# Half of a weight butterfly moved from VectorE to GpSimd

## The chip, the cores and the metric

One Trainium2 chip, eight cores. Each core runs the same program on one of the eight sequences of the batch (4096 rows of 1024, float32). No data goes between the cores. The metric is the device time of one execution in microseconds, that of the slowest core. The names of the engines are those of the profile: PE is TensorE's matmuls (PEld its weight loads), DVE is VectorE, ACT is ScalarE, POOL is GpSimd, SP is SyncE, which issues the DMAs.

## The reference

The reference is one layer of three steps, each on the layer norm of the running sum x:

```python
x = x + 0.5 * ffn(layernorm(x))
x = x + attn(layernorm(x), Wq)
x = x + 0.5 * ffn(layernorm(x))

# ffn: y = real(ifft(fft(x) @ w)) + bias, w complex 1024x1024 with some 1% of its entries kept
# attn: 16 heads of 64, q = x @ Wq, k = v = x; tril(q k^T) v, no softmax
```

The ffn is linear in x, so the two Fourier transforms and the complex weight w can be folded into one real matrix M of 1024x1024. The kernel does that on the chip, once at its start, and uses M for both ffn steps.

## The kernel before

**Two parts.** For some 100 us each core builds its weights: M from w and a table of cosines and sines, then the query weights. After that the 32 groups of 128 rows run through the three steps, two groups at a time, in a loop written out by hand for every engine. Each engine has its own list of instructions, and semaphores order them. The main part is PE's: its matmuls come nearly without a gap.

**Split float16.** Matmuls are done in float16 on split operands. A weight becomes a coarse float16 plane, written by ACT with a scale (`wMX`, line 853), and a rest, written by DVE from the float32 value and that plane (`wMY`, line 1124). The same holds for the activations: pU by ACT, pV by DVE (`ve_rest`, line 933). PE multiplies both pairs and adds.

**The stages around the change.** M comes from two butterflies over the result of two transforms on PE. The outer loop is `for at in range(4)`; I call a pass of it a stage, 0 to 3. In a stage:

- PE has finished four banks of PSUM (semaphore `m_v`). ACT copies one half of them to SBUF (`vc`, line 841).
- DVE forms the first butterfly from PSUM and `vc` into `vt` (lines 1107 and 1108, semaphore `m_vt`, two counts a stage).
- DVE forms the second butterfly from the two halves of `vt` into `mst[at % 2]`: the sum (line 1115) and then the difference (line 1117), semaphore `m_mf`, two counts a stage.
- For each half of `mst`, n = 0 and 1, ACT writes 1024 columns of `wMX` (semaphore `m_mx`) and DVE 1024 columns of `wMY` (`m_my`).

All of these instructions work on 128 partitions and 1024 elements; vt, mst and vc are float32 in SBUF. vt is one buffer and mst two. Ahead of stage at + 2 the semaphores `m_mx` and `m_my` of stage at are waited for, since they free the buffer of mst.

**Around the stages.** In stages 1 and 2 ACT also squares parts of the query weights (`sc_qsum`, line 810), whose DMA it waits for. Behind stage 2, DVE reduces the norm of the query weights (line 1130) and writes pV of group 0 (`ve_rest(ve, 1, 0)`). Before stage 3 ACT writes pU of groups 0 and 1, in between `vc` and `wMX`. In stage 3 DVE writes pV of group 1 between the first and the second butterfly.

PE transposes group 0 behind its last transform, waits until pU and pV of group 0 have been read from PSUM (`pe_t_read`), transposes group 1, and then runs the ffn matmuls of the first two groups (`pe_first`, line 440). It takes the blocks 0, 4, 1, 5, 2, 6, which come from stages 0 to 2, for both groups, and only then the blocks 3 and 7, which come from stage 3.

Behind stage 3 DVE runs three `wQY` (line 1011), the residual addition of group 0 (`ve_ffn`, line 952), which waits for PE and for that group's bias (`m_b`), then a further `wQY`, the residual addition of group 1, and so on.

**POOL's list.** Small instructions for the norms (`gp_rstd`) and the scales of M (`gp_scales(gp, 0, 0.5)`), then two bias additions on R of the first two groups (`gp_bias`, line 343, 128x1024 float32, both inputs in SBUF), which wait for `m_my` of 2 and 4, that is for the end of stages 0 and 1; then the scales of the query weights, four memsets of sU and sV, and the main part's list.

Of the kernel before, what the change touches and what calls it, by code (L numbers as in the profile page):

```python
# [12 lines left out]
ALU = mybir.AluOpType  # L13
# [11 lines left out]
QK = 1.0 / 512.0  # L25
# [17 lines left out]
def build_program():  # L43
# [15 lines left out]
    with contextlib.ExitStack() as S0:  # L59
# [9 lines left out]
        def sem(name):  # L69
            return E0(nc.semaphore(name))  # L70
# [21 lines left out]
        m_vc = sem("m_vc")  # L92
        m_vt = sem("m_vt")
        m_mf = sem("m_mf")
        m_mx = sem("m_mx")
        m_my = sem("m_my")
        m_nm = sem("m_nm")
# [98 lines left out]
        with contextlib.ExitStack() as S1:  # L196
            vt = S1.enter_context(nc.sbuf_tensor("vt", [128, 2048], F32))
# [111 lines left out]
        def gp_scales(gp, m, undo):  # L309
# [11 lines left out]
            gp.tensor_scalar(sc_(m, 4), sc_(m, 1), undo / WS, None,  # L321
                             op0=ALU.mult).then_inc(m_sc[m], 1)

        def gp_rstd(gp, k, g):
            gp.wait_ge(m_mv[k], g + 1)
            if g >= 2:

                gp.wait_ge(m_n[k], g - 1)
            r2 = rstd[k][g % 2]
            if k == 1:  # L330
                gp.tensor_scalar(r2[:, 0:1], mv[k][g % 2][:, 1:2], EPS, None,
                                 op0=ALU.add).then_inc(m_ve[k], 1)
            else:
                vs2 = VS * VS if k == 2 else 1.0
                gp.tensor_scalar(r2[:, 0:1], mv[k][g % 2][:, 3:4], 1.0 / D / vs2, EPS / vs2,  # L335
                                 op0=ALU.mult, op1=ALU.add).then_inc(m_ve[k], 1)
            gp.wait_ge(m_ve[k], g + 1)
            gp.tensor_tensor(r2[:, 1:2], r2[:, 0:1], sexp[:, 0:1], op=ALU.pow).then_inc(m_rs[k], 1)  # L338
# [6 lines left out]
        @block.gpsimd  # L345
        def _(gp):
            gp.memset(s_ones[:, :], 1.0).then_inc(m_ones, 1)
            gp.memset(sexp[:, 0:1], -0.5).then_inc(m_exp, 1)
            gp.memset(sexp[:, 1:2], 0.5).then_inc(m_exp, 1)
            gp.wait_ge(m_exp, 2)  # L350
            gp_rstd(gp, 1, 0)
            gp_rstd(gp, 1, 1)
            gp_scales(gp, 0, 0.5)
            gp.wait_ge(m_bh, 1)
            gp.wait_ge(m_my, 2)
            gp_bias(gp, 1, 0)
            gp.wait_ge(m_my, 4)
            gp_bias(gp, 1, 1)
            gp_scales(gp, 1, 1.0 / QK)
            gp.wait_ge(m_v, 4)  # L360
            for j in range(2):
                gp.memset(sU[j][:, :], 0.0).then_inc(m_sz, 1)
                gp.memset(sV[j][:, :], 0.0).then_inc(m_sz, 1)
            gp_rstd(gp, 2, 0)
            for P in range(NP):
                a, b, a1, b1, a2, b2 = [2 * P - 2 + i for i in range(6)]
                gp_rstd(gp, 2, b1)
                if P < NP - 1:
                    gp_rstd(gp, 1, a2)
                if P:  # L370
                    gp.wait_ge(m_n[2], b1 + 1)
                    gp_bias(gp, 3, b)
                if P < NP - 1:
                    gp_rstd(gp, 1, b2)
                    gp.wait_ge(m_n[1], b2 + 1)
                    gp_bias(gp, 1, a2)
                    gp_bias(gp, 1, b2)
                gp_rstd(gp, 3, a1)
                if P < NP - 1:
                    gp_rstd(gp, 2, a2)  # L380
                    gp.wait_ge(m_n[2], a2 + 1)
                gp_bias(gp, 3, a1)
                gp_rstd(gp, 3, b1)
            gp_bias(gp, 3, NG - 1)
# [429 lines left out]
        def _(se):  # L814
# [21 lines left out]
            for at in range(4):  # L836
                se.wait_ge(m_v, at + 1)
                if at:
                    se.wait_ge(m_vt, 2 * at)
                b0 = 2048 * (at % 2)  # L840
                se.copy(vc[:, :], ps_all[:, b0 + 1024:b0 + 2048]).then_inc(m_vc, 1)
                if at in (1, 2):
                    se.wait_ge(m_dq[1], 64)
                    sc_qsum(se, 2 + 2 * at)
                    sc_qsum(se, 3 + 2 * at)
                if at == 3:
                    sc_round(se, 1, 0)
                    sc_round(se, 1, 1)
                se.wait_ge(m_sc[0], 6)
                for n in range(2):  # L850
                    ab = at + 4 * n
                    se.wait_ge(m_mf, 2 * at + n + 1)
                    se.activation(wMX[:, 1024 * ab:1024 * (ab + 1)],
                                  mst[at % 2][:, 1024 * n:1024 * (n + 1)],
                                  AF.Copy, scale=sc_(0, 2)).then_inc(m_mx, 1)
# [217 lines left out]
        def _(ve):  # L1073
# [24 lines left out]
            for at in range(4):  # L1098
                b0 = 2048 * (at % 2)
                v3 = ps_all[:, b0:b0 + 1024].rearrange("p (x c) -> p x c", x=2)  # L1100
                c3 = vc[:, :].rearrange("p (x c) -> p x c", x=2)
                t4 = vt[:, :].rearrange("p (x s c) -> p x s c", x=2, s=2)
                m2 = mst[at % 2]
                ve.wait_ge(m_vc, at + 1)
                if at:
                    ve.wait_ge(m_mf, 2 * at)
                ve.tensor_tensor(t4[:, :, 0, :], v3, c3, op=ALU.add).then_inc(m_vt, 1)
                ve.tensor_tensor(t4[:, :, 1, :], v3, c3, op=ALU.subtract).then_inc(m_vt, 1)
                if at == 3:
                    ve_rest(ve, 1, 1)  # L1110
                ve.wait_ge(m_vt, 2 * at + 2)
                if at >= 2:
                    ve.wait_ge(m_mx, 2 * at - 2)
                    ve.wait_ge(m_my, 2 * at - 2)
                ve.tensor_tensor(m2[:, 0:1024], vt[:, 0:1024], vt[:, 1024:2048],
                                 op=ALU.add).then_inc(m_mf, 1)
                ve.tensor_tensor(m2[:, 1024:2048], vt[:, 0:1024], vt[:, 1024:2048],
                                 op=ALU.subtract).then_inc(m_mf, 1)
                for n in range(2):
                    ab = at + 4 * n  # L1120
                    ve.wait_ge(m_sc[0], 6)
                    ve.wait_ge(m_mf, 2 * at + n + 1)
                    ve.wait_ge(m_mx, 2 * at + n + 1)
                    ve.scalar_tensor_tensor(wMY[:, 1024 * ab:1024 * (ab + 1)],
                                            m2[:, 1024 * n:1024 * (n + 1)], sc_(0, 3),
                                            wMX[:, 1024 * ab:1024 * (ab + 1)],
                                            op0=ALU.mult, op1=ALU.subtract).then_inc(m_my, 1)
                if at == 2:
                    ve.wait_ge(m_nm, 2)
                    ve.tensor_reduce(snv[:, 1:2], ps_A[0][:, 0:8], axis=AX.X,  # L1130
                                     op=ALU.add).then_inc(m_nv, 1)
                    ve_rest(ve, 1, 0)
# [156 lines left out]
```

## Time and profile before

| | us |
|---|---|
| median of 3 runs (1003.59 to 1004.97) | 1003.94 |
| the profiled execution | 1001.72 |
| span of its slowest core (core 6) | 999.8 |
| span of the other cores | 994.9 to 999.4 |
| PE busy in the span | 944.1 (94%) |
| DVE busy | 711.8 (71%) |
| ACT busy | 419.8 (42%) |
| POOL busy | 234.9 (23%) |

All rows are of core 6 unless another is named. Times in a timeline are microseconds from the start of the core's span: start, length, engine, line, operation, written tile, read tiles, count; in brackets the idle time of the engine before it and what ended it. One execution was profiled, so its own time and not the median belongs to the rows; it lies 1.9 us above its slowest span.

### The profile page before, as it was taken

The numbers are of one execution on the slowest core, as the hardware profiler recorded it, in microseconds if no ns is written. First come the engines' busy times: TensorE is split into PE (matmuls) and PEld (weight loads), VectorE is DVE, ScalarE is ACT, GpSimd is POOL, SyncE is SP. The second block draws the span as 40 slices with busy tenths as digits, with TensorE's granted clock in tenths as the row PEclk, the third lists the DMA queues.
The fourth block names the chain that finished last, engine by engine and source line by source line (L and its number), as shares of the span: only waits on it lengthen the run. The fifth ranks groups of instructions, "written<-read, shape, count | busy, mean of one in ns | idle before, by whom it ended". The sixth has DMA issues, their size and how long they took to land.

```text
span 999.8 us, 23088 instructions; the slowest of 8 cores (994.9 to 999.8 us)
## 1 busy us (share of the span) xinstructions
PE 944.1 (94%) x8660; PEld 639.1 (64%) x8660; DVE 711.8 (71%) x884; ACT 419.8 (42%) x614; POOL 234.9 (23%) x279
## 2 busy tenths in 40 slices
PE   1897699999999999999999999999999999999997
PEld 1685375757667576767576665757675666757574
DVE  5978868686777758586767777585857686775654
ACT  2665635252534335352525344352525343442522
POOL 0014023213130413232131403132221314031302
PEclk9998799999999999999999999999999999999999
DMA  9652200202020110102020101101020201000001
GB/s 274 216 163 90 85 2 2 85 2 85 2 79 9 43 43 23 64 2 86 2 85 2 71 16 43 43 23 64 2 86 2 85 3 65 22 23 23 1 23 64
DMA packets 14988, 52.46 MB, mean 52 GB/s; under 512 B 1569, under 2 KB 1825, under 8 KB 14881
## 3 DMA queue, kind: packets, MB, share of 16 engines
q1 hardware_dynamic: 14882, 51.00, 15.0%
q8 instruction: 72, 1.18, 0.5%
q14 instruction: 34, 0.28, 0.1%
HBM read 34.22 MB, written 16.78 MB: 51 GB/s over the span
## 4 chain that ended last, share of the span: by engine, by line
PE 84%; DVE 5%; issue 4%; ACT 4%; DMA 2%; SPq 0%; DVEq 0%; ACTq 0%; POOL 0%; POOLq 0%
PE ps_A L410 38%; PE ps_A L452 11%; PE ps_A L455 11%; PE ps_T L390 9%; PE ps_T L471 3%; PE ps_B L504 3%; PE ps_B L515 3%; PE ps_S L487 2%; PE ps_A L440 1%; DVE qY L961 1%; DMA tst<-tab 1%; ACT qX L738 1%; PE ps_all L538 1%; DMA wqA<-wq 1%; PE ps_all L540 1%
## 5 line engine op out<-in xcount | busy, mean ns | idle before, releaser
L410 PE MATMUL ps_A<-wMX,pU 128*128 128x512 f16 x976 | 226.0, 379 | 1.3 <-ACT pU L729 1.3
L410 PE MATMUL ps_A<-wMY,pV 128*128 128x512 f16 x976 | 226.2, 379 | 0.0
L343 POOL TENSOR_TENSOR R<-R,sbias 128x1024 f32<-128x1024 f32 x64 | 150.2, 2357 | 53.6 <-DVE nA L913 21.2
L410 PEld LDWEIGHTS ps_A<-wMX,pU 128*128 128x128 f16 x976 | 91.8, 98 | 101.2 <-issue 1.5
L410 PEld LDWEIGHTS ps_A<-wMY,pV 128*128 128x128 f16 x976 | 93.0, 98 | 98.7
L747 ACT ACTIVATE sX<-sM 128x1024 f16<-128x1024 f32 x64 | 67.6, 1057 | 191.2 <-DVE sM L974 140.3
L452 PE MATMUL ps_A<-qU,wQX 128*128 128x256 f16 x1024 | 134.6, 275 | 4.1 <-DVE qV L928 4.1
L961 DVE SCALAR_TENSOR_TENSOR qY<-ps_A,qX 128x512 f16<-128x512 f32 x64 | 44.3, 692 | 129.8 <-ACT qX L738 129.8
L335 POOL TENSOR_SCALAR rstd<-mv 128x1 f32<-128x1 f32 x64 | 12.3, 192 | 519.4 <-ACT sqj L775 519.3
L455 PE MATMUL ps_A<-qV,wQY 128*128 128x256 f16 x1024 | 133.6, 274 | 0.0
L452 PEld LDWEIGHTS ps_A<-qU,wQX 128*128 128x128 f16 x1024 | 98.1, 98 | 22.7 <-issue 4.9
L455 PEld LDWEIGHTS ps_A<-qV,wQY 128*128 128x128 f16 x1024 | 100.6, 98 | 12.1
L729 ACT ACTIVATE pU<-ps_T 128x1024 f16<-128x1024 f32 x64 | 65.5, 1023 | 93.2 <-PE ps_T L390 93.2
L933 DVE SCALAR_TENSOR_TENSOR pV<-pU,ps_T 128x1024 f16<-128x1024 f16 x64 | 78.1, 1221 | 21.5 <-ACT pU L729 21.5
L738 ACT ACTIVATE qX<-ps_A 128x512 f16<-128x512 f32 x64 | 37.6, 587 | 124.8 <-PE ps_A L455 124.8
L974 DVE TENSOR_TENSOR sM<-ps_T,smask 128x1024 f32<-128x1024 f32 x64 | 78.1, 1220 | 16.1 <-PE ps_T L471 16.1
L983 DVE SCALAR_TENSOR_TENSOR sY<-sX,sM 128x1024 f16<-128x1024 f16 x64 | 78.0, 1219 | 4.8 <-ACT sX L747 4.8
L775 ACT ACTIVATE sqj<-R,mv 128x1024 f32<-128x1024 f32 x64 | 73.5, 1149 | 6.7 <-ACT sqj L772 0.7
L390 PE MATMUL ps_T<-sid,nA 128*128 128x128 f32 x512 | 67.9, 276 | 5.2 <-DVE pV L933 5.1
L390 PEld LDWEIGHTS ps_T<-sid,nA 128*128 128x128 f32 x512 | 58.7, 143 | 11.7 <-issue 5.8
L718 ACT ACTIVATE qU<-ps_T 128x1024 f16<-128x1024 f32 x32 | 32.7, 1023 | 73.8 <-PE ps_T L390 73.8
L338 POOL TENSOR_TENSOR rstd<-rstd,sexp 128x1 f32<-128x1 f32 x96 | 57.0, 594 | 15.1 <-POOL rstd L335 0.9
(106 smaller groups left out, 1363.9 us busy)
## 6 DMA issues: line engine op xcount, KB each, us to landing
R<-x SPq DMA_DIRECT2D x32, 512.0 KB, 3.5
out<-R SPq DMA_DIRECT2D x31, 512.0 KB, 2.6
wqA<-wq SPq DMA_DIRECT2D x8, 512.0 KB, 7.0
wst<-wra SPq DMA_DIRECT2D x4, 512.0 KB, 10.5
wst<-wrb SPq DMA_DIRECT2D x4, 512.0 KB, 11.8
wst<-wia SPq DMA_DIRECT2D x4, 512.0 KB, 12.5
wst<-wib SPq DMA_DIRECT2D x4, 512.0 KB, 14.3
tst<-tab SPq DMA_DIRECT2D x2, 1024.0 KB, 14.3
```

Of the source, the lines that this page charges most:

```text
L338: gp.tensor_tensor(r2[:, 1:2], r2[:, 0:1], sexp[:, 0:1], op=ALU.pow).then_inc(m_rs[k], 1)
L343: gp.tensor_tensor(r[:, :], r[:, :], sbias[:, :], op=ALU.add).then_inc(m_b[k], 1)
L390: last = pe.matmul(ps_T[:, 128 * i:128 * (i + 1)], src[:, 128 * i:128 * (i + 1)], sid[:, :], is_transpose=True, start=(i % 4 == 0), stop=( ...
L410: last = pe.matmul(ps_A[a][:, 512 * h:512 * (h + 1)], plane[:, 128 * kb:128 * (kb + 1)], w[:, 1024 * kb + 512 * h:1024 * kb + 512 * (h + 1 ...
L452: pe.matmul(slot, tile128(wQX, kb, ob), qU[:, 256 * kb:256 * (kb + 1)], start=(kb == 0), stop=False)
L455: last = pe.matmul(slot, tile128(wQY, kb, ob), qV[:, 256 * kb:256 * (kb + 1)], start=False, stop=(kb == 7))
L729: se.activation(pU[i % 3][:, :], ps_T[:, :], AF.Copy, scale=1.0 / SPH).then_inc(m_pu[k], 1)
L747: se.activation(sX[g % 2][:, 1024 * w:1024 * (w + 1)], sM[n % 2][:, :], AF.Copy, scale=VA / VS).then_inc(m_ax, 1)
L775: se.activation(sqj[:, :], R[g % NSLOT][:, :], AF.Square, bias=m[:, 2:3], accum_out=m[:, 3:4]).then_inc(m_mv[k], 1)
L933: ve.scalar_tensor_tensor(pV[i][:, :], pU[i][:, :], 1.0 - SPH, ps_T[:, :], op0=ALU.mult, op1=ALU.add).then_inc(m_pv[k], 1)
L974: ve.tensor_tensor(sM[n % 2][:, :].rearrange("p (h q) -> p h q", q=128), src[:, :].rearrange("p (h q) -> p h q", q=128), smask[:, :].unsqu ...
L983: ve.scalar_tensor_tensor(sY[g % 2][:, 1024 * w:1024 * (w + 1)], sX[g % 2][:, 1024 * w:1024 * (w + 1)], -VS * VA, sM[n % 2][:, :], op0=ALU ...
```

## The change

The difference of the second butterfly is done on POOL for all four stages, on a semaphore of its own, `m_md`. DVE keeps the sum, and `m_mf` now counts one a stage. ACT and DVE wait for `m_mf` ahead of half 0 and for `m_md` ahead of half 1, and DVE waits for both before it writes vt again. On POOL, `gp_diff` waits for both halves of vt, and from stage 2 on for the buffer of mst. The two bias additions go behind the fourth difference and lose their waits for `m_my`; the scales of the query weights stand between the third and the fourth difference. PE's and SP's lists are unchanged.

```diff
+        def gp_diff(gp, at):
+            gp.wait_ge(m_vt, 2 * at + 2)
+            if at >= 2:
+                gp.wait_ge(m_mx, 2 * at - 2)
+                gp.wait_ge(m_my, 2 * at - 2)
+            gp.tensor_tensor(mst[at % 2][:, 1024:2048], vt[:, 0:1024], vt[:, 1024:2048],
+                             op=ALU.subtract).then_inc(m_md, 1)
+
...
             gp_scales(gp, 0, 0.5)
+            gp_diff(gp, 0)
+            gp_diff(gp, 1)
+            gp_diff(gp, 2)
+            gp_scales(gp, 1, 1.0 / QK)
+            gp_diff(gp, 3)
             gp.wait_ge(m_bh, 1)
-            gp.wait_ge(m_my, 2)
             gp_bias(gp, 1, 0)
-            gp.wait_ge(m_my, 4)
             gp_bias(gp, 1, 1)
-            gp_scales(gp, 1, 1.0 / QK)
...
-                    se.wait_ge(m_mf, 2 * at + n + 1)
+                    se.wait_ge((m_mf, m_md)[n], at + 1)
...
                 if at:
-                    ve.wait_ge(m_mf, 2 * at)
+                    ve.wait_ge(m_mf, at)
+                    ve.wait_ge(m_md, at)
...
                 ve.tensor_tensor(m2[:, 0:1024], vt[:, 0:1024], vt[:, 1024:2048],
                                  op=ALU.add).then_inc(m_mf, 1)
-                ve.tensor_tensor(m2[:, 1024:2048], vt[:, 0:1024], vt[:, 1024:2048],
-                                 op=ALU.subtract).then_inc(m_mf, 1)
...
-                    ve.wait_ge(m_mf, 2 * at + n + 1)
+                    ve.wait_ge((m_mf, m_md)[n], at + 1)
```

## Rows read from the trace of the kernel before

**Rows 1.** The page, busy time, share and instructions of each engine.

```profile
PE 944.1 (94%) x8660; PEld 639.1 (64%) x8660; DVE 711.8 (71%) x884; ACT 419.8 (42%) x614; POOL 234.9 (23%) x279
```

**Rows 2.** Chain of waits, 60 to 200 us: start, length, what.

```profile
70.34 1.24 DVE mst L1115
...
91.58 1.23 DVE pV L933
93.05 1.94 PE ps_T L390 x8
94.99 13.52 PE ps_A L440 x56
```

**Rows 3.** Timeline of DVE, 50 to 165 us: start, length, instruction, idle before it.

```profile
64.65 0.82 DVE L913 TENSOR_SCALAR nA<-R,mv,rstd 128x1024 f32<-128x1024 f32 x1
...
67.88 1.23 DVE L1107 TENSOR_TENSOR vt<-ps_all,vc 128x1024 f32<-128x1024 f32 x1 [0.70 <-ACT vc L841]
69.03 1.22 DVE L1108 TENSOR_TENSOR vt<-ps_all,vc 128x1024 f32<-128x1024 f32 x1
70.34 1.23 DVE L1115 TENSOR_TENSOR mst<-vt 128x1024 f32<-128x1024 f32 x1
71.49 1.22 DVE L1117 TENSOR_TENSOR mst<-vt 128x1024 f32<-128x1024 f32 x1
72.93 2.48 DVE L1124 SCALAR_TENSOR_TENSOR wMY<-mst,scal,wMX 128x1024 f16<-128x1024 f32 x2 [0.22 <-ACT wMX L853]
75.32 1.22 DVE L1107 TENSOR_TENSOR vt<-ps_all,vc 128x1024 f32<-128x1024 f32 x1
...
77.78 1.34 DVE L1115 TENSOR_TENSOR mst<-vt 128x1024 f32<-128x1024 f32 x1
...
83.45 1.22 DVE L1107 TENSOR_TENSOR vt<-ps_all,vc 128x1024 f32<-128x1024 f32 x1
84.59 1.21 DVE L1108 TENSOR_TENSOR vt<-ps_all,vc 128x1024 f32<-128x1024 f32 x1
86.04 1.23 DVE L1115 TENSOR_TENSOR mst<-vt 128x1024 f32<-128x1024 f32 x1 [0.24 <-DVE vt L1108]
...
91.01 0.16 DVE L1130 TENSOR_REDUCE snv<-ps_A 128x1 f32<-128x8 f32 x1
...
108.61 1.28 DVE L952 SCALAR_TENSOR_TENSOR R<-ps_A,scal,R 128x1024 f32<-128x1024 f32 x1 [2.61 <-PE ps_A L440]
...
114.14 1.28 DVE L1011 SCALAR_TENSOR_TENSOR wQY<-wqB,scal,wQX 128x1024 f16<-128x1024 f32 x1
```

**Rows 4.** Timeline of ACT, 50 to 101 us.

```profile
71.66 2.29 ACT L853 ACTIVATE wMX<-mst,scal 128x1024 f16<-128x1024 f32 x2 [3.88 <-DVE mst L1115]
...
77.52 1.06 ACT L810 ACTIVATE junk<-wqA 128x1024 f32<-128x1024 f32 x1 [2.67 <-DMA wqA<-wq]
```

**Rows 5.** Timeline of DVE on core 5, 65 to 100 us.

```profile
74.75 1.22 DVE L1107 TENSOR_TENSOR vt<-ps_all,vc 128x1024 f32<-128x1024 f32 x1
...
82.28 1.22 DVE L1107 TENSOR_TENSOR vt<-ps_all,vc 128x1024 f32<-128x1024 f32 x1
```

**Rows 6.** Timeline of POOL, 50 to 175 us.

```profile
63.38 0.22 POOL L331 TENSOR_SCALAR rstd<-mv 128x1 f32<-128x1 f32 x1 [62.05 <-DVE mv L905]
...
64.85 0.70 POOL L331 TENSOR_SCALAR rstd<-mv 128x1 f32<-128x1 f32 x1 [0.54 <-DVE mv L905]
...
75.62 2.41 POOL L343 TENSOR_TENSOR R<-R,sbias 128x1024 f32<-128x1024 f32 x1 [6.51 <-DVE wMY L1124]
83.74 2.42 POOL L343 TENSOR_TENSOR R<-R,sbias 128x1024 f32<-128x1024 f32 x1 [5.71 <-DVE wMY L1124]
...
115.20 0.27 POOL L335 TENSOR_SCALAR rstd<-mv 128x1 f32<-128x1 f32 x1 [2.61 <-ACT sqj L775]
```

**Rows 7.** Cores: span and mean granted TensorE clock.

```profile
core 5: 999.2 us, clock 0.986
```

**Rows 8.** Busy time by stretch: PE, PEld, DVE, ACT, POOL, granted PE clock, DMA.

```profile
93.00:95.00 2.00, 1.95 (x9) 1.85 (x10) 2.00 (x2) 0.00 (x0) 1.92 (x5) 0.50 0.96 334
```

More of the change, by code:

```diff
@@ L94, in build_program @@
         m_mf = sem("m_mf")
+        m_md = sem("m_md")
         m_mx = sem("m_mx")
```

## The prediction

> **What bounds the kernel now.** I read the busy table first: PE is busy 94% of the span, DVE 71%, POOL 23% [rows 1]. So almost everything that delays PE's start into the main part comes out again at the end, and POOL has room by the average. The question is then which wait sets the weight transform. The chain of waits, in order of time, gives it: through the stages it alternates between DVE (`vt`, the sum in `mst` at 70.34) and ACT (`wMX`), then goes through pV of the first group at 91.58, eight transposes at 93.05, and from 94.99 on it is PE's 56 matmuls of the first pair, 13.52 us [rows 2]. PE had been idle before 93.05: those transposes wait for pV, which DVE executes only behind the whole of stage 2. A delay of stages 0 to 2 is therefore a delay of PE, one to one.
>
> The timelines of DVE, ACT and POOL show a stage from inside (stage 0). vt is whole at 69.03 + 1.22 = 70.25; the sum runs 70.34 to 71.57; the difference follows at 71.49; ACT starts wMX of half 0 at 71.66, straight behind the sum; DVE can't start wMY of half 0 before 72.93, 1.27 after that ACT start; two wMY take until 75.32, where stage 1 begins, 1.20 each [rows 3, 4]. The reader is to see that DVE executes the difference in the 1.36 us between the sum's end and 72.93, in which it would else wait for ACT. Stage lengths are 7.44 (67.88 to 75.32), 8.13 (75.32 to 83.45) and 7.56 (83.45 to 91.01) [rows 3]. Stage 1 is longer on this core since ACT waited 2.67 us for the query weights [rows 4]; on core 5, which has no such wait, it is 82.28 - 74.75 = 7.53 [rows 5].
>
> **What is removed: four differences of 1.22 us on DVE.** Worth about nothing in stages 0 to 2: the path there is sum, ACT half 0, wMY 0, wMY 1, and the difference lies in a hole of 1.36 us. In stage 3 DVE is idle for 2.61 us before the residual addition of group 0 anyway, which waits for PE [rows 3]. Two small gains are real: POOL's bias additions at 75.62 and 83.74 [rows 6] leave the middle of the stages. The first one brushed stage 1's sum, which took 1.34 instead of 1.23 [rows 3]: 0.11 us at most.
>
> **What the new POOL difference costs.** The nearest row is the bias addition, the same kind of instruction on the same shape: 2.41 and 2.42 us [rows 6], twice DVE's 1.22. Its inputs, vt and vt, lie in SBUF, as those of DVE's sum (vt, vt) and of wMY (mst, wMX) do. Whether the two engines can read together decides the case. The rows bear on it like this:
> - POOL's small rstd instruction beside DVE's nA (64.65 to 65.47): 0.70 instead of 0.22, and it ended at 65.55, 0.08 after nA [rows 3, 6]. POOL was held to the end of DVE's instruction, with 0.14 of its own time already spent under cover.
> - POOL's rstd at 115.20, 0.27 long, ended at 115.47, beside DVE's wQY (wqB and wQX, two SBUF inputs) that ended at 114.14 + 1.28 = 115.42 [rows 3, 6]. Held again, by the very kind of instruction in question.
> - The reverse: stage 1's sum started 0.25 before POOL's bias ended (75.62 + 2.41 = 78.03) and ended at 79.12, 1.09 after it; a full sum takes 1.23 [rows 3, 6].
> I take it that they exclude each other. The bounds: no contention at all (rival 1), or full exclusion with POOL first (rival 2). If they shared the port by halves instead, the two works would still add up, and the difference would end at the same moment; so only "contend or not" has a price.
>
> The Trainium skill (page "SBUF — State Buffer", section "Who interferes with whom") says in effect that a VectorE instruction with two SBUF inputs contends with a GpSimd instruction that reads SBUF, that the later one blocks fully, and that the order of issue decides which. By that rule the sum is the one below, and with the order reversed it is rival 2. The held rows above agree; no row has two long instructions of this kind side by side.
>
> **A stage, DVE first.** Both engines wait for vt. DVE's sum starts 0.09 after vt; POOL's bias started 0.21 after the wMY it waited for (72.93 + 2.48 = 75.41 to 75.62) [rows 3, 6]. So DVE gets in first by some 0.1 us and POOL is held. From the stage's start: vt whole 2.37; sum's start 0.09; sum 1.23; difference 2.41 - 0.14 = 2.27; signal to ACT 0.10 (estimate: 0.09 from DVE to ACT, 71.57 to 71.66); ACT half 1 to wMY 1, 1.27; wMY 1 to the next stage 1.20. Sum 8.53 against 7.44: +1.09. wMY 0 is held by POOL from 72.93 to 73.8, ends about 75.0 and so hides before wMY 1 at 75.2.
>
> - Stage 0: 75.32 becomes 76.41, +1.09.
> - Stage 1: 76.41 + 8.53 = 84.94 instead of 83.45, so +1.49 in all on core 6, whose ACT wait swallows 0.6. On core 5 it is +1.00 for the stage, 2.09 in all.
> - Stage 2: its sum starts 0.24 after vt already before (83.45 + 1.13 + 1.22 = 85.80 to 86.04), so 8.68 against 7.56: +1.12. The `wMX` half 1, `vc` and pU behind it on ACT add 0.1.
> So pV of group 0 and PE's transposes come 2.7 later on core 6 and 3.3 on core 5. Core 6 spans 999.8 and core 5 999.2 [rows 7]: both end near 1002.5. PE waits longer in between, but it came back from that wait at a granted clock of 0.50 already [rows 8], the 1.2 GHz level, so I add nothing for the clock.
>
> **Stage 3 and the biases.** The biases now come behind difference 3, in the middle of DVE's sum, two wMY and three wQY. Difference 3 can start when vt is whole, before the sum, since DVE does pV of group 1 in between, and it holds the sum by perhaps 0.2. Bias 0 (2.27) then fits between sum and wMY 0 but for 2.27 - 1.36 = 0.9; bias 1 between the two wMY costs up to another 2.3, less some 0.2 of start under cover. That is 3.1 to 3.2 for DVE, against the 2.61 of idle time before the residual addition, which PE sets [rows 3]. What sticks out is 0.5; if POOL is kept out behind wMY 0 it is nothing. I take 0.3. PE itself needs the last wMY only for the blocks 3 and 7, the last 8 of the 56 matmuls, at 108.51 - 8 x 0.24 = 106.6 before, some 109.3 after [rows 2]; wMY is whole near 108.2.
>
> **Costed at nothing.** `gp_scales` of the query weights stays behind stage 2's reduction, as before, and ACT wants it only after stage 3. The memsets of sU and sV move behind the biases; their first use is in the attention part, far behind. PE's statistics matmul and first transposes wait for stage 2's vt, now at 87.3: they run in PE's wait before 93.05, at no cost unless they came later than pV of group 0. The extra semaphore wait per stage on DVE stands ahead of an instruction whose data come from ACT. SP's loads wait for PE's and ACT's counts of before; only the query weights' tail (`m_qx`, `m_qy`) shifts with the rest.
>
> **Sum.** +2.7 (stages 0 to 2) and +0.3 (stage 3): +3.0. The profiled execution took 1001.72, its span 999.8, with 1.9 around it: it becomes 1004.7. The median shown is 2.2 above that execution, 1003.94; with +3.0 it is 1006.9.
>
> **Rivals.**
> 1. *No contention* (ends on the other side: not slower). Then difference 0 runs 70.46 to 72.87, ACT half 1 starts at 72.97 instead of 72.8 (71.66 + 2.29/2), and wMY 1 is 0.1 late; stage 1 saves its brushed 0.11; stage 2 gets 0.1. Together within 0.3: 1004.0. It decides at wMY 0: if that starts 1.27 behind ACT's half 0 with POOL's difference in flight, this is it. For it: POOL's bias ran 2.41 beside DVE's L1107 and L1108 without slowing them, but these read only one operand from SBUF. Against it: the held rows above.
> 2. *POOL first.* If POOL takes the port ahead of the sum, the stage is 2.37 + 0.14 + 2.41 + 1.10 + 0.09 + 1.27 + 1.20 + 1.20 = 9.78, +2.34; three times that, less the 0.7 that core 6's ACT wait covers, plus 0.3: +6.6, 1010.5. For it: the margin of some 0.1 us is thin, and stage 2's sum gets away 0.24 behind vt. Against it: POOL has the same two extra waits in front of it there, and needs 0.14 before it reads.
> 3. *Biases in a row.* If both biases run ahead of stage 3's sum, DVE loses 4.5 + 0.2 there, 2.1 more than its idle time covers, and the last wMY comes after PE wants it: 1008.7.
> 4. *A real gain*: DVE's freed time moves something on the path up. I find nothing but the brushed 0.11, below what can be told.
>
> **How the numbers follow.** Forecast 1006.9 (its own range 1005.6 to 1008.0, from which core is slowest and how much stage 3 shows): 0.62. Rival 1: 0.14. Rival 2: 0.12. Rival 3: 0.09. Rival 4: 0.03. A change of 0.2%, 2.0 us, is about what can be told from none, so slower begins at 1005.95. Some 0.08 of the forecast's 0.62 falls under it: slower 0.54 + 0.12 + 0.09 = 0.75, same 0.08 + 0.13 = 0.21, faster 0.04. For 8 in 10 the range reaches to rival 1 and most of rival 2's side: 1004.0 to 1010.0.
>
> **What would show it.** Right: POOL's `mst` difference lasts about 3.3 us (70.46 to 73.8) as recorded, wMY 0 is lengthened or starts at the difference's end, stages 0 and 2 are 8.5 to 8.7 long, and pV of group 0 starts near 94.3 on core 6. The step on the order is wrong if stage sums last 3 us or start 2.4 late; the step on contention if the difference lasts 2.4 and wMY 0 starts 1.3 behind ACT. Stage 3 is wrong if DVE's idle time before the residual addition of group 0 is still over 1 us. The forecast as a whole falls if stages 0 to 2 together are under 1 us longer than before.

## The result

The changed kernel takes 1006.00 us (median of 21 runs), the kernel before beside it 1003.59 (21 runs). The ratio is 1.0024, with a 95% interval of 1.0017 to 1.0031: 1.7 to 3.1 us slower. On another chip, in the run "again" below, the same kernel came out at a ratio of 1.0036 (1.0023 to 1.0049). The forecast of +3.0 us lies in both intervals. A ratio here compares only those executions in which no core was held back by a lower granted clock throughout, while a median is over all of them, so the two can differ by some 0.1%.

**The page of the changed kernel**, its busy table (as [rows 1] of before). POOL has gained 14.8 us of recorded time, although the four differences need only 4 x 2.35 = 9.4; the rest is time in which its instructions are held. DVE, which lost four instructions of 1.22 us, is as busy as before (711.8, now 712.2):

```profile
PE 945.3 (94%) x8660; PEld 640.1 (64%) x8660; DVE 712.2 (71%) x880; ACT 420.0 (42%) x614; POOL 249.7 (25%) x283
```

**Timeline of DVE in the changed kernel, core 0**, which answers [rows 3]; the line numbers are those of the changed file (L1120 is vt, L1127 the sum, L1134 wMY, L944 pV, L1022 wQY, L963 the residual addition):

```profile
70.87 1.21 DVE L1120 TENSOR_TENSOR vt<-ps_all,vc 128x1024 f32<-128x1024 f32 x1
72.19 1.23 DVE L1127 TENSOR_TENSOR mst<-vt 128x1024 f32<-128x1024 f32 x1
74.77 1.99 DVE L1134 SCALAR_TENSOR_TENSOR wMY<-mst,scal,wMX 128x1024 f16<-128x1024 f32 x1 [1.36 <-ACT wMX L864]
77.04 1.29 DVE L1134 SCALAR_TENSOR_TENSOR wMY<-mst,scal,wMX 128x1024 f16<-128x1024 f32 x1 [0.28 <-ACT wMX L864]
...
95.92 1.22 DVE L944 SCALAR_TENSOR_TENSOR pV<-pU,ps_T 128x1024 f16<-128x1024 f16 x1 [0.47 <-ACT pU L740]
...
100.57 1.22 DVE L944 SCALAR_TENSOR_TENSOR pV<-pU,ps_T 128x1024 f16<-128x1024 f16 x1 [1.16 <-ACT pU L740]
101.71 1.40 DVE L1127 TENSOR_TENSOR mst<-vt 128x1024 f32<-128x1024 f32 x1
104.47 5.24 DVE L1134 SCALAR_TENSOR_TENSOR wMY<-mst,scal,wMX 128x1024 f16<-128x1024 f32 x2 [1.36 <-ACT wMX L864]
109.63 3.67 DVE L1022 SCALAR_TENSOR_TENSOR wQY<-wqA,scal,wQX 128x1024 f16<-128x1024 f32 x3
113.22 1.27 DVE L963 SCALAR_TENSOR_TENSOR R<-ps_A,scal,R 128x1024 f32<-128x1024 f32 x1
```

**Timeline of POOL, the same core**, which answers [rows 6] (L330 is the difference, L352 the biases):

```profile
72.24 3.44 POOL L330 TENSOR_TENSOR mst<-vt 128x1024 f32<-128x1024 f32 x1 [2.26 <-DVE vt L1120]
...
89.35 3.40 POOL L330 TENSOR_TENSOR mst<-vt 128x1024 f32<-128x1024 f32 x1 [5.17 <-DVE vt L1120]
...
99.68 2.35 POOL L330 TENSOR_TENSOR mst<-vt 128x1024 f32<-128x1024 f32 x1 [1.76 <-DVE vt L1120]
101.99 6.63 POOL L352 TENSOR_TENSOR R<-R,sbias 128x1024 f32<-128x1024 f32 x2
```

Read the two side by side. In stage 0 the sum runs 72.19 to 73.42 at its usual length. POOL's difference is recorded from 72.24 to 75.68, 3.44 long: it ends 2.26 behind the sum's end, so it did its work after the sum. In stage 3 the difference starts at 99.68, while DVE waits for pU of group 1; it then runs beside pV (from 100.57), which has one operand in PSUM, and lasts 2.35. Back to stage 0: wMY of half 0, which starts at 74.77, lasts 1.99 and ends at 76.76, 1.08 behind POOL's end. Each of the two was held by the other once in a stage.

**Timeline of ACT, the same core** (L864 is wMX), which answers [rows 4]. Half 0 follows the sum as before; half 1 now waits 1.11 us for POOL, and this wait is where the stage grows:

```profile
73.51 1.15 ACT L864 ACTIVATE wMX<-mst,scal 128x1024 f16<-128x1024 f32 x1 [3.88 <-DVE mst L1127]
75.77 1.15 ACT L864 ACTIVATE wMX<-mst,scal 128x1024 f16<-128x1024 f32 x1 [1.11 <-POOL mst L330]
```

**Chain of waits, the same core** (start, length, what), which answers [rows 2]. POOL's difference has taken the place of DVE's sum in it, and in stage 3, where the chain of before ran through PE's 56 matmuls, POOL's biases stand on this core:

```profile
72.24 3.45 POOL mst L330
75.77 1.16 ACT wMX L864
...
101.99 6.64 POOL R L352 x2
```

One table for all eight cores, worked out from DVE's timelines: a stage's length is the distance between the starts of the first vt instruction of two stages (for stage 2 to the reduction), then the distance from pV of group 0 to the residual addition of group 0, and DVE's idle time ahead of the latter. Means over the cores, us:

| kernel | stage 0 | stage 1 | stage 2 | pV to residual | idle ahead |
|---|---|---|---|---|---|
| before | 7.44 | 7.83 | 7.56 | 16.52 | 2.26 |
| changed | 8.50 | 8.48 | 8.56 | 17.33 | 0.00 |
| changed, "again" | 8.49 | 8.48 | 8.59 | 17.77 | 0.41 |

Stages 0 to 2 are 2.7 us longer together on average (25.54 against 22.83). In stage 1 before, a wait for the query weights made three cores longer than the others' 7.5 (7.71, 8.13 and 9.16); the changed stage hides that wait, and all cores are within 0.02 of each other.

**Stage 3, who sets the residual addition.** The last matmuls of group 0 are the four ahead of this row of PE, changed kernel, core 0:

```profile
111.84 1.03 PE L451 MATMUL ps_A<-wMX,pU 128*128 128x512 f16 x4
```

In the kernel before, the residual addition starts 0.26 or 0.27 us behind the start of that row on all eight cores: it waits for PE alone. In the changed kernel the distance is 1.38, 0.27, 0.27, 0.57, 0.86, 1.30, 0.27 and 1.45 on cores 0 to 7. So DVE comes up to 1.2 us behind PE there, 0.5 on average, and most on cores 7 and 0, which have the longest spans; on cores 1, 2 and 6 the two come together.

The profiled execution's slowest span grew by more, from 999.8 to 1005.1. It adds up as follows from core 6 before to core 0 after: the start of stage 0, +1.85 (67.88 to 69.73, ahead of everything changed; ACT waits 3.64 us for the query weights there, 2.65 before); stages 0 to 2, +2.44; pU's order, +0.05; pV to residual addition, +0.27; the rest, +0.69. The first is no work of the change, and it is part of why the medians differ by less. Of the last that is not shown: from the residual addition to the end it takes 891.9 to 892.1 us on cores 0, 5 and 7 of the changed kernel, where DVE comes more than 1 us behind PE, and 890.8 to 891.3 on its other cores and on all cores of before.

### The profile page after: what moved, and what is told of

It is laid out like the page before. It is cut to its first block, busy times and chain, and to the rows that moved or that the text cites. A ratio compares the mean times of both kernels' runs of the same rounds, so it can differ in the third digit from the quotient of the medians.

```text
span 1005.1 us, 23097 instructions; the slowest of 8 cores (1001.2 to 1005.1 us)
## 1 busy us (share of the span) xinstructions
PE 945.3 (94%) x8660; PEld 640.1 (64%) x8660; DVE 712.2 (71%) x880; ACT 420.0 (42%) x614; POOL 249.7 (25%) x283
## 4 chain that ended last, share of the span: by engine, by line
PE 80%; DVE 6%; issue 4%; DMA 4%; ACT 3%; POOL 2%; SPq 0%; DVEq 0%; ACTq 0%; POOLq 0%
PE ps_A L421 38%; PE ps_A L463 11%; PE ps_A L466 11%; PE ps_T L401 8%; PE ps_T L482 3%; PE ps_B L515 3%; PE ps_B L526 3%; DMA wst<-wib 3%; PE ps_S L498 2%; DVE qY L972 1%; ACT qX L749 1%; POOL mst L330 1%; DMA wqA<-wq 1%; PE ps_A L437 1%; POOL R L352 1%
## 5 line engine op out<-in xcount | busy, mean ns | idle before, releaser
L352 POOL TENSOR_TENSOR R<-R,sbias 128x1024 f32<-128x1024 f32 x64 | 152.0, 2386 | 42.3 <-DVE nA L924 22.1
L944 DVE SCALAR_TENSOR_TENSOR pV<-pU,ps_T 128x1024 f16<-128x1024 f16 x64 | 78.1, 1220 | 22.5 <-ACT pU L740 22.5
```

The lines of the kernel that those rows point to most:

```text
L352: gp.tensor_tensor(r[:, :], r[:, :], sbias[:, :], op=ALU.add).then_inc(m_b[k], 1)
L944: ve.scalar_tensor_tensor(pV[i][:, :], pU[i][:, :], 1.0 - SPH, ps_T[:, :], op0=ALU.mult, op1=ALU.add).then_inc(m_pv[k], 1)
```

## The experiments

The theory (A): POOL's difference and DVE's instructions with two SBUF inputs exclude each other; that, and nothing else, lengthens the stages. The main rival (B): POOL is simply the slower engine, and half 1 waits for it anyway.

### again

No edit; the changed kernel on the chip of the next three.

> The changed kernel itself, for a comparison on the chip of the next three. Theory A (GpSimd's difference and VectorE's instructions with two SBUF inputs exclude each other): stages 0 and 2 last 8.5 us, the difference 3.4, wMY half 0 is stretched to some 2.0, the time is 2 to 3 us over the kernel before. Theory B (no exclusion, GpSimd is only the slower engine): the same total, since both have to give what was measured.

Measured: 1006.09 us, ratio 1.0036 (1.0023 to 1.0049). Theory A expected 2 to 3 us, and 3.6 lies over that, with 2.3 at the lower end of the interval; both theories allowed the same total. The stages are 8.49, 8.48 and 8.59, the difference 3.40 to 3.45 in stages 0 to 2 on all cores. What differs is stage 3: DVE still has idle time ahead of the residual addition on seven of eight cores, 0.21 to 0.79 us. PE set the end there: on core 0 its last matmuls took 1.22 us for four, at a granted clock of 0.81, where they took 1.03 at 1.00 in the changed kernel's first profile. The kernel before shows the same 1.22 on several cores of before_again, so it is not the change's doing.

### sum_psum: the collision taken away, the rest kept

```diff
+                one = ps_all[:, b0:b0 + 1024] if at < 3 else vt[:, 0:1024]
-                ve.tensor_tensor(m2[:, 0:1024], vt[:, 0:1024], vt[:, 1024:2048],
+                ve.tensor_tensor(m2[:, 0:1024], one, vt[:, 1024:2048],
...
-                    pe.wait_ge(m_vt, 2 * (at - 1))
+                    pe.wait_ge(m_mf, at - 1)
...
-            pe.wait_ge(m_vt, 6)
+            pe.wait_ge(m_mf, 3)
```

(PE waits for the sum, since the sum now reads the bank that PE writes next.)

> In stages 0 to 2 VectorE's sum takes its first operand straight from PSUM and not from vt (same shape and length of the instruction, wrong values for M), so it has one SBUF input only. GpSimd's difference is untouched. Theory A: nothing holds the difference, it lasts 2.35 to 2.41, is through before wMY half 0 wants to start, wMY is 1.28 long again and stages 0 and 2 are back at 7.5 (from 8.5); 2 us less than the changed kernel, within 1 us of the kernel before (stage 3 is unchanged and still costs VectorE its idle time). Theory B: the difference still comes as late as before, the stages stay at 8.5 and the time at +2.4.

Measured: 1002.88 us against 1002.82 of before, ratio 1.0003 (0.9994 to 1.0012). Stages 7.45, 7.70, 7.57. Timelines of DVE and POOL in sum_psum, core 3:

```profile
70.98 1.23 DVE L1128 TENSOR_TENSOR mst<-ps_all,vt 128x1024 f32<-128x1024 f32 x1
73.57 2.50 DVE L1135 SCALAR_TENSOR_TENSOR wMY<-mst,scal,wMX 128x1024 f16<-128x1024 f32 x2 [1.36 <-ACT wMX L864]
...
71.03 2.40 POOL L330 TENSOR_TENSOR mst<-vt 128x1024 f32<-128x1024 f32 x1 [1.11 <-DVE vt L1120]
```

The same two instructions, started at the same distance, now run side by side: the sum 1.23, the difference 2.40. It is through at 73.43, 0.14 ahead of wMY of half 0, so nothing is held, and the stage is 7.46 long. All that the change lost in stages 0 to 2 came from one operand's place. B, which expected 8.5, is out. Against "again", the changed kernel on the same chip, the median is 3.2 us less and stages 0 to 2 are 2.8 us shorter together. The result is also not faster than before: DVE's freed 1.22 us a stage bought nothing.

Stage 3 was left as in the changed kernel, and it still has its price. Timelines of DVE and PE in sum_psum, core 4:

```profile
107.27 1.27 DVE L963 SCALAR_TENSOR_TENSOR R<-ps_A,scal,R 128x1024 f32<-128x1024 f32 x1
...
92.35 2.75 PE L451 MATMUL ps_A<-wMX,pU 128*128 128x512 f16 x12
...
103.91 1.02 PE L451 MATMUL ps_A<-wMX,pU 128*128 128x512 f16 x4 [1.03 <-DVE wMY L1135]
```

PE is at full speed here from the start and then waits 1.03 us for the last wMY, and pV to the residual addition takes 17.30 us with no idle time on DVE. On all eight cores that distance is 17.29 to 17.31: it is the length of DVE's own chain once the biases are in it.

### no_difference: what freeing DVE could give at most

```diff
-                ve.tensor_tensor(m2[:, 1024:2048], vt[:, 0:1024], vt[:, 1024:2048],
-                                 op=ALU.subtract).then_inc(m_mf, 1)
...
-                                  mst[at % 2][:, 1024 * n:1024 * (n + 1)],
+                                  mst[at % 2][:, 0:1024],
```

(and the same operand in wMY, with the counts of m_mf halved; on the kernel before)

> The kernel before with the difference left out altogether: both halves of M's planes are made from the sum (wrong values for M), nothing on GpSimd in its place. It bounds what freeing VectorE can give. If the difference lies in the hole between sum and wMY half 0, as forecast, the stages stay at 7.4 to 7.5 and the time is within 0.3 us of before; VectorE is then idle 1.36 before wMY half 0. If VectorE's work and not the chain sets the stage, each stage is 1.1 shorter and the time some 3 us less.

Measured: 1002.04 us (before, on that chip: 1003.26), ratio 0.9993 (0.9984 to 1.0002); stages 7.44, 7.81, 7.57. Timeline of DVE in no_difference, core 3:

```profile
70.31 1.23 DVE L1115 TENSOR_TENSOR mst<-vt 128x1024 f32<-128x1024 f32 x1
72.90 2.48 DVE L1122 SCALAR_TENSOR_TENSOR wMY<-mst,scal,wMX 128x1024 f16<-128x1024 f32 x2 [1.36 <-ACT wMX L853]
```

wMY of half 0 starts 2.59 behind the sum's start, as it does with the difference in between (70.34 to 72.93 in [rows 3]). The hole that the difference filled is 1.36 us of waiting for ACT. Leaving the work out altogether gains nothing that can be told, so moving it could gain no more than that interval leaves, 1.6 us.

### write_only: which use of SBUF collides

```diff
-            gp.tensor_tensor(mst[at % 2][:, 1024:2048], vt[:, 0:1024], vt[:, 1024:2048],
-                             op=ALU.subtract).then_inc(m_md, 1)
+            for q in range(3):
+                gp.memset(mst[at % 2][:, 1024:2048], 0.5).then_inc((m_mz, m_mz, m_md)[q], 1)
+                if q < 2:
+                    gp.wait_ge(m_mz, 2 * at + q + 1)
```

> In place of the difference GpSimd writes a constant into that half of mst three times, one after the other (wrong values for M): it writes SBUF and reads nothing, for about as long. If it is GpSimd's reading that collides with VectorE's second input, sum (1.23) and wMY half 0 (1.28) keep their lengths while GpSimd writes, and the three memsets take their own time of 3 us or so. If any use of SBUF by GpSimd collides, the first memset is held to the sum's end (some 1.1 longer than the others) and wMY half 0 is stretched as in the changed kernel.

A single execution, 1004.37 us; the median of before on that chip is 1003.26. Timelines of DVE and POOL in write_only, core 1:

```profile
70.94 1.23 DVE L1130 TENSOR_TENSOR mst<-vt 128x1024 f32<-128x1024 f32 x1
73.53 1.28 DVE L1137 SCALAR_TENSOR_TENSOR wMY<-mst,scal,wMX 128x1024 f16<-128x1024 f32 x1 [1.36 <-ACT wMX L867]
...
70.96 3.10 POOL L332 MEMSET mst<- 128x1024 f32 x3 [0.84 <-DVE vt L1123]
```

POOL writes from 70.96 to 74.06, all through the sum and into wMY of half 0, and both keep their full speed: 1.23 and 1.28. So POOL's writing does not collide with a second SBUF input of DVE; its reading does, being what the difference has and the memsets lack (besides the arithmetic, which no run takes apart). The stages are 8.13, 8.12 and 8.23, longer than 7.5 because half 1 is ready later: ACT starts on it at 74.15, 1.89 behind half 0.

### pool_first: the order turned round

```diff
+                ve.wait_ge(m_md, at + 1)
                 ve.tensor_tensor(m2[:, 0:1024], vt[:, 0:1024], vt[:, 1024:2048],
                                  op=ALU.add).then_inc(m_mf, 1)
```

> The changed kernel with one more wait: VectorE's sum waits until GpSimd's difference is through. It prices rival 2, GpSimd first. By the forecast's sum a stage is 9.7 to 9.8 us (8.5 in the changed kernel), the difference lasts 2.35 to 2.41 since nothing holds it, wMY half 0 is 1.28 long; stages 0 to 2 are 3.7 longer together than in the changed kernel, the time 3.5 to 4 us over it. If full blocking is wrong and the two only share, the changed kernel already lost as much and this one is within 1 us of it.

Measured: 1011.21 us, ratio 1.0080 (1.0061 to 1.0099), some 8 us over before and 5 over the changed kernel as measured on two other chips. More was lost than the 3.5 to 4 us expected: stages 9.98, 9.96, 10.04, together 4.4 us longer than in the changed kernel. Timelines of DVE and POOL in pool_first, core 4:

```profile
73.53 1.23 DVE L1128 TENSOR_TENSOR mst<-vt 128x1024 f32<-128x1024 f32 x1 [2.63 <-POOL mst L330]
76.11 2.48 DVE L1135 SCALAR_TENSOR_TENSOR wMY<-mst,scal,wMX 128x1024 f16<-128x1024 f32 x2 [1.36 <-ACT wMX L864]
...
71.04 2.38 POOL L330 TENSOR_TENSOR mst<-vt 128x1024 f32<-128x1024 f32 x1 [1.34 <-DVE vt L1120]
...
105.19 3.28 DVE L1128 TENSOR_TENSOR mst<-vt 128x1024 f32<-128x1024 f32 x1 [0.34 <-POOL mst L330]
...
105.04 5.65 POOL L352 TENSOR_TENSOR R<-R,sbias 128x1024 f32<-128x1024 f32 x2
```

The sum's start is 73.53 - 73.42 = 0.11 behind POOL's end, and the whole of POOL's 2.4 us stands in the path. The stage is 0.2 longer than rival 2's 9.78, since a wait passes before the sum is sent off, where a merely blocked sum would have had its start behind it. With the wait the order costs 1.5 us a stage, by rival 2's sum it would be 1.3. What decides it is a small distance: in the changed kernel the sum started 0.05, 0.04 and 0.03 us ahead of POOL's record in stages 0, 1 and 2 on core 0, and 0.02 to 0.05 ahead of it in all 48 stages of the two profiles.

The last two rows, of stage 3, show the reverse order without a wait between the two. POOL's first bias got in 0.15 us ahead of the sum, and the sum is recorded at 3.28 us in place of 1.23, 3.28 or 3.29 on all eight cores. It ends at 108.47, 1.08 behind the end of that bias (105.04 + 2.35 = 107.39). So DVE's instruction is held over a whole one of POOL's, as POOL's is over DVE's.

### biases_back and biases_alone: stage 3

```diff
             gp_diff(gp, 0)
+            gp.wait_ge(m_bh, 1)
+            gp.wait_ge(m_my, 2)
+            gp_bias(gp, 1, 0)
             gp_diff(gp, 1)
+            gp.wait_ge(m_my, 4)
+            gp_bias(gp, 1, 1)
             gp_diff(gp, 2)
             gp_scales(gp, 1, 1.0 / QK)
             gp_diff(gp, 3)
-            gp.wait_ge(m_bh, 1)
-            gp_bias(gp, 1, 0)
-            gp_bias(gp, 1, 1)
```

> The four differences on GpSimd as in the change, but the two bias additions back where they were, behind the ends of stages 0 and 1. Theory A with VectorE first: the bias in stage 1 and 2 ends some 0.2 us after vt is whole and holds the sum by 0.1, so stages 1 and 2 are 8.5 to 8.7; in stage 3 VectorE is held by some 0.2 alone and its idle time before the residual addition of group 0 is back at 1 us or more (0.0 in the changed kernel). Time 0.3 to 0.8 us below the changed kernel. Rival (order): behind the bias GpSimd takes the difference at once, ahead of VectorE's sum; stages 1 and 2 are then 9.7 and the time is 2 us over the changed kernel.

Measured: 1006.29 us, ratio 1.0037 (1.0024 to 1.0050), no less than "again". Stages 8.49, 8.57, 8.58. The order rival is wrong: with the difference right behind the bias in POOL's list, a sum that is already waiting goes first. Timelines of DVE and POOL in biases_back, core 5 (L1129 is the sum, L352 the bias):

```profile
79.35 1.31 DVE L1129 TENSOR_TENSOR mst<-vt 128x1024 f32<-128x1024 f32 x1
...
111.51 1.28 DVE L965 SCALAR_TENSOR_TENSOR R<-ps_A,scal,R 128x1024 f32<-128x1024 f32 x1 [2.24 <-PE ps_A L453]
...
77.19 2.39 POOL L352 TENSOR_TENSOR R<-R,sbias 128x1024 f32<-128x1024 f32 x1 [2.85 <-DVE wMY L1136]
79.53 3.39 POOL L330 TENSOR_TENSOR mst<-vt 128x1024 f32<-128x1024 f32 x1
```

DVE's idle time in stage 3 is back at 2.47 on average, and the time did not fall by the 0.3 to 0.8 us expected. On this chip PE's matmuls set the end already in "again", on seven of eight cores, so the biases took idle time there. The run was not made on the chip of the result, where DVE comes behind PE on five cores.

biases_alone is the other half: the kernel before, differences on DVE, only the biases moved.

```diff
             gp_scales(gp, 0, 0.5)
+            gp_scales(gp, 1, 1.0 / QK)
             gp.wait_ge(m_bh, 1)
-            gp.wait_ge(m_my, 2)
+            gp.wait_ge(m_mf, 7)
             gp_bias(gp, 1, 0)
-            gp.wait_ge(m_my, 4)
             gp_bias(gp, 1, 1)
-            gp_scales(gp, 1, 1.0 / QK)
```

> The kernel before with all differences on VectorE; only the two bias additions go to stage 3, behind its sum, as in the change. Theory A: stages 0 to 2 as before less the brushed 0.1; in stage 3 the biases hold the difference and both wMY, the idle 2 to 3 us of VectorE before the residual addition of group 0 are used up, and 0 to 1 us sticks out: within 1 us of the kernel before. Theory B: the biases run beside VectorE, its idle time stays over 2 us, the time equals that before.

Measured: 1004.14 us (before, on that chip: 1002.82), ratio 1.0020 (1.0004 to 1.0037); stages 7.44, 7.99, 7.56; DVE's idle time 0.00 on all cores. Timelines of DVE and POOL in biases_alone, core 3:

```profile
101.25 6.39 DVE L1123 SCALAR_TENSOR_TENSOR wMY<-mst,scal,wMX 128x1024 f16<-128x1024 f32 x2 [0.22 <-ACT wMX L852]
...
100.10 6.45 POOL L343 TENSOR_TENSOR R<-R,sbias 128x1024 f32<-128x1024 f32 x2 [5.11 <-DVE mst L1114]
```

Two wMY of 2.48 together take 6.39 and two biases of 4.7 take 6.45: they go in turns. Here DVE also has the difference to do in stage 3, and more sticks out than in the changed kernel: the residual addition starts 1.24 to 1.65 us behind the start of PE's third group of four matmuls, on all eight cores, where 0.27 is PE's own distance, so DVE is 1.0 to 1.4 us late. The medians differ by 1.3 us and the ratio gives 2.0 (0.4 to 3.7), more than the 0 to 1 us expected. This run shows that the biases in stage 3 cost time by themselves; the size is not settled.

### before_again

> The kernel before itself, to see how its profile varies from one execution to the next. Stages 0 and 2 at 7.44 and 7.56 on every core; stage 1 between 7.5 and 9 by the wait for the query weights; the stretch from pV of group 0 to the residual addition of group 0 set by PE, with 1 to 3 us of idle time on VectorE. If that stretch is over 17 us here too (16.5 on average in the profile of before, 17.1 to 17.8 in the runs of the last call), it is PE's granted clock that varies, and not the change.

Measured: 1001.87 us, ratio 0.9999 (0.9978 to 1.0020). Stages 7.44, 7.66, 7.56. The stretch from pV to the residual addition varies from 14.73 to 17.43 between its cores, so it isn't over 17 by itself. With no bias in stage 3 it is PE that sets this stretch. The windows of PE's wait ahead of the transposes of group 1 and of the work behind it show why it varies (stretch, busy time and count of PE, PEld, DVE, ACT and POOL, granted clock, DMA share, GB/s), before_again, core 4, and below it core 2:

```profile
88.75:91.45 2.70, 0.00 (x0) 0.03 (x1) 2.22 (x4) 1.12 (x2) 1.48 (x4) 1.00 0.91 311
91.45:94.00 2.55, 2.55 (x16) 1.68 (x17) 2.27 (x3) 1.02 (x1) 2.47 (x6) 1.00 1.12 416
```

```profile
88.76:92.46 3.70, 0.00 (x1) 0.03 (x1) 3.29 (x5) 2.12 (x3) 1.41 (x4) 0.82 0.96 255
92.46:95.00 2.54, 2.54 (x10) 1.97 (x11) 2.02 (x2) 0.50 (x1) 2.46 (x6) 0.50 0.80 224
```

Core 4 waited 2.70 us and came back at 1.00, the 2.4 GHz level; core 2 waited 3.70 and came back at 0.50, the 1.2 GHz level. The first has its residual addition 14.76 behind pV, the second 17.43. The changed kernel, core 0, the same two windows:

```profile
90.64:97.40 6.76, 0.00 (x1) 0.03 (x1) 4.77 (x5) 4.12 (x4) 3.58 (x5) 0.72 0.84 305
97.40:100.40 3.00, 3.00 (x12) 2.13 (x12) 2.01 (x2) 0.96 (x1) 1.16 (x4) 0.50 0.00 0
```

Some cores of the kernel before thus save up to 2.7 us that no core of the changed kernel saves: the least distance there is 17.29. The clock alone doesn't explain that. The eight transposes behind the wait took 1.94 us on 15 of the 16 cores of the changed kernel's two profiles and 1.85 on one, so PE came back slow on all of them; but 17.29 us is also DVE's own chain, and sum_psum, core 4, takes as long with PE at full speed. The loss shows only in part in the time, since the slowest core counts, and the slowest core of before had been at 0.50 already [rows 8]: on the chip of "again" the mean of the eight spans grew by 4.0 us with the change and the slowest by 3.4.

### first_group_early: a try at a faster kernel

If pV of group 0 sets PE's start one to one, it should pay to write it earlier (the two calls of before are shortened here):

```diff
                 for n in range(2):
                     ...
                     se.activation(wMX[...]).then_inc(m_mx, 1)
+                    if at == 2 and n == 0:
+                        sc_round(se, 1, 0)
...
                     ve.scalar_tensor_tensor(wMY[...]).then_inc(m_my, 1)
+                    if at == 2 and n == 0:
+                        ve_rest(ve, 1, 0)
```

(with the two old calls, of ACT in stage 3 and of DVE behind the reduction, taken out; on the kernel before)

> The kernel before with the differences on VectorE, and only the order of the first group's planes changed: in stage 2 ACT writes pU of group 0 between the two wMX, and VectorE pV of group 0 between the two wMY, ahead of the reduction. The theory that PE's start waits for nothing but pV of group 0 (one to one, as the change's cost came out) expects: pV starts near 89.8 (91.6 before), PE's wait ahead of the transposes of group 1 falls from 5.1 to 3.3 us, the residual addition of group 0 is 1.8 earlier, the time 1.8 less than before; more (up to 3 us more on some cores) if the shorter wait keeps PE's granted clock at 1.00, as it was on two or three cores of the kernel before. Rival: the shortened wait is eaten up by the last wMY of stage 2, which PE needs as well: then less than 1 us.

> The same kernel as first_group_early, once more, since the executions of that run and of the kernel before beside it were disturbed. There, on a core of the undisturbed die, the granted clock was 0.81 before PE's transforms ended, so the first transposes came at 89.2 instead of 86.9, and VectorE waited 2.77 us for pU in front of pV. The theory expects, where PE's transforms end near 87 (clock 1.00): pV of group 0 at 89.8, a time 1.8 us or more under before. The rival, now with a mechanism: pU waits for PE's first transposes anyway, ACT's and VectorE's second halves of stage 2 stand behind it, and what PE gains the wMY of half 1 loses: within 0.5 us of before.

The first run says nothing on the time: in it the kernel before, too, took 1027.33 us, against 1002 to 1004 elsewhere. In the second: 1002.83 us, ratio 1.0000 (0.9991 to 1.0009). Timelines of DVE and PE in first_group_early_2, core 2:

```profile
91.83 1.22 DVE L934 SCALAR_TENSOR_TENSOR pV<-pU,ps_T 128x1024 f16<-128x1024 f16 x1 [1.81 <-ACT pU L729]
...
89.53 1.07 PE L390 MATMUL ps_T<-sid,nA 128*128 128x128 f32 x8
```

On this core PE's own transposes of group 0 come at 89.53, so DVE waits 1.81 us for pU in front of pV, and the second wMY of the stage stands behind it. The forecast had taken core 6's 86.90 for every core. On core 5 the transposes came at 87.64 and pV early, at 89.94, and there the second mechanism shows (PE, the same run, core 5):

```profile
91.41 1.07 PE L390 MATMUL ps_T<-sid,nA 128*128 128x128 f32 x8 [2.71 <-DVE pV L934]
92.90 4.35 PE L440 MATMUL ps_A<-wMX,pU 128*128 128x512 f16 x12 [0.41 <-DVE snv L1133]
97.09 2.75 PE L440 MATMUL ps_A<-wMY,pV 128*128 128x512 f16 x12
```

PE transposed at once, at full speed, and then waited again, for the reduction that now stands behind the second wMY; the first twelve matmuls took 4.35 us where the next twelve took 2.75. The rival is right in size, and the mechanism that it names, that the end of stage 2 takes back what pV gains, stands in these rows of core 5; how much of the loss is the clock's was not taken apart. No kernel run here beats the one before.

## Why the prediction was right

- **Exclusion, not sharing of time.** Shown: the sum keeps its 1.23 us while the difference beside it takes 3.44. It was argued from small held instructions and a brush of 0.11 us. One of them was weak ground: nA reads only one 128x1024 operand, so the row beside it isn't a case of two SBUF inputs. The full-length rows are the difference of 3.44, wMY of 1.99 and, with POOL first, the sum of 3.28 in pool_first; sum_psum turns it off by moving one operand.
- **The length of a stage**, 8.53 (8.68 for stage 2) forecast, 8.50, 8.48 and 8.56 measured. Stage 2 was 0.1 too long: the sum did start 0.23 behind vt, but POOL's difference ended 2.20 behind the sum's end (92.75 against 90.55) where 2.27 was charged, and the small terms came out 0.01 or 0.02 shorter each. The difference's recorded 3.44 us had been put at 3.3.
- **The removed work is worth nothing.** Shown by no_difference: the stages keep their length, and the interval of its ratio leaves 1.6 us of gain at the very most.
- **DVE goes first.** Right in all 48 stages, but the margin was mis-sized: some 0.1 us was forecast from POOL's start of 0.21 behind its signal; POOL started 0.16 behind vt (72.08 to 72.24), 0.05 behind the sum, and 0.02 to 0.05 over both profiles. That 0.21 had been read from an instruction with a further wait in front of it. With a margin this small, that DVE went first was partly luck: the rows of before didn't settle it.
- **Stage 3.** DVE's chain from the sum's start to the residual addition is 113.22 - 101.71 = 11.51 us against 108.61 - 2.61 - 97.36 = 8.64 before (97.36 is the sum's start in the timeline of before), +2.9 where 3.1 to 3.2 was forecast. That 0.3 of it would stick out was the right kind of term, but its size depends on the core and the chip: nothing to 1.2 us, 0.5 on average, in the profile of the result, and in "again" 0.3 on one core and nothing on the other seven. sum_psum and biases_alone show the same cost. Rival 3 (both biases ahead of the sum) didn't occur, as a waiting DVE instruction goes in between two of POOL's.
- **No cost for the clock.** Right for the slowest core; too narrow as a statement of the kernel, as it was read on one core. Some other cores of the kernel before come out of the wait at the 2.4 GHz level (core 1 in the profile of before, cores 1, 4, 5 and 6 in before_again); no core of the changed kernel does.
- **The total**, +3.0 forecast, +2.4 (1.7 to 3.1) and on the other chip +3.6 (2.3 to 4.9) measured. For stages 0 to 2 the forecast was +2.7 on core 6 and +3.3 on core 5; the profiles show +2.4 and +3.0, and +1.4 on core 2, which had waited longest for the query weights (24.17 before, 25.55 after). The mean over the cores is +2.7. Stage 3 adds 0 to 1.2 instead of 0.3. So the total came out near 3.0 with stages 0 to 2 taken 0.3 too long and stage 3 too short for some cores; that the two made up for each other is luck. Why the slowest core's time grew by 2.4 on one chip and 3.6 on the other was not taken apart.

The Trainium skill's page "SBUF — State Buffer", section "Who interferes with whom", says that such a DVE instruction contends with a GpSimd instruction that reads SBUF, and not with one that only writes it. Both halves are now in rows of this case: held at 3.44 and 1.99 with the reading difference, free at 1.23 and 1.28 beside memsets.

## What to carry to other kernels

Before work is moved from one engine to another, look at what the first engine does with the time: here the difference filled a 1.36 us wait for ACT, and taking it out altogether gained nothing. Two elementwise instructions with all their inputs in SBUF, one on DVE and one on GpSimd, cost nearly their sum and not their maximum (1.23 and 2.35 alone, 3.49 from the first start to the last end); with one operand of DVE's in PSUM, or with GpSimd only writing, they run side by side. And a wait read on the slowest core of one execution can be another on the others: read the row on several cores before a reordering is built on it.

## What had not been expected

- Order among held instructions: where both engines had several instructions to do, they took turns (two wMY of 2.48 in 6.39 us, two biases of 4.7 in 6.45 us). The one already waiting went in before the other engine's next one.
- DVE's sum went first by 0.02 to 0.05 us in all 48 stages of two profiles on different chips. With the order forced the other way a stage took 9.98 us instead of 8.50.
- PE came back from a wait of 2.70 us at either clock level: at 1.00 on core 4 of before_again, and with eight transposes in 1.94 us instead of 1.07 on core 0 of first_group_early_2. Core 1 of before came back at full speed from 3.69 us, in 1.06, where core 5 took 1.94 behind the same wait.
